# A pairwise-interaction tower on one Trainium2 core: quads' own products in three units, and the halves of the products added in other places

## The chip, the cores and the metric

One core of a Trainium2 chip runs the whole program. The metric is the device time of one execution in microseconds (us), the median of the runs shown.

## What is computed

A batch of 2048 rows has 32 ids each. Every id picks a row of 64 numbers out of its field's table. For each of the 496 pairs of fields (x before y) the two embeddings are joined by a 64x64 matrix of the pair; the 496 numbers and 16 context features go through three dense layers. All is float32.

```python
e = jnp.stack([tbl_0[ids[:, 0]], ..., tbl_31[ids[:, 31]]], axis=1)   # 2048 x 32 x 64
pw = jnp.einsum('bpi,pij->bpj', e[:, ids_x, :], w)                   # 496 pairs
z = jnp.einsum('bpj,bpj->bp', pw, e[:, ids_y, :])
h = jnp.concatenate([z, dense_ctx], axis=1)                          # 2048 x 512
h = jnp.maximum(h @ W_top1 + b_top1, 0.0)
h = jnp.maximum(h @ W_top2 + b_top2, 0.0)
y = h @ W_top3
```

## The kernel before

The batch is cut into 4 tiles of 512 rows. Two fields are a duo (m), two duos a quad (q). Each engine runs its own program; all of them walk through one list, `EVENTS`, that fixes the order by hand, and they meet at semaphores.

**GpSimd** gathers. A duo of a tile needs 8 indirect DMAs (line 233: 128 rows of one field each) into one of 6 slots of `emb`. A slot is free when the duo that lay in it has been transposed; `ahead(n)` lets the first 10 duos of all be gathered only two duos ahead, the others of tile 0 three, later ones six. From round 10 of tile 0 on at most four gathers are issued in a round.

**TensorE** transposes a duo into the PSUM bank `x_ps` (line 312), so that the 64 numbers of each of its two fields lie on 64 partitions. ScalarE copies it into one of 8 slots of `e_t` (line 431) and, in quarters of 32 partitions, into `quad_t` (line 442), where one tile holds half of the numbers of all four fields of a quad.

A **unit** is a pair of matmuls (lines 332 and 333), one on the upper and one on the lower half of the array, that multiply a source field by the matrices of four (or two) pairs. VectorE multiplies the result by `quad_t` or `e_t` (line 419), and writes `prod`. A low unit and its high unit give the two halves of the same four pairs: their products have to be added. The pairs inside a quad are made in other units: "duo" units for the pairs of two neighbouring duos, and "twin" units that hold the two pairs inside these duos and leave half of their columns unused. A tile has 128 units, 16 of them duo and twin. Four units are a **round**: two low units and their two high ones, or with duos and twins among them. Units run at most 3 ahead of VectorE (`MAIN`).

A round's products are summed over the partitions by **reducing** matmuls into `z_ps` (line 355), three rounds later (`PAST`). Each of the 8 matmuls of a round writes one of four strips of 32 partitions, so that four run at once. In a **folded** round GpSimd first adds the high half of `prod` to the low half by an accumulating DMA (line 245, 1 MB), and four matmuls do. `FOLDS` names 20 rounds of tiles 0 to 2 and 21 of tile 3, 81 in all; rounds with a duo unit can't be folded. GpSimd issues a round's fold behind the gathers of this round, on the same queue.

After 8 rounds ScalarE copies `z_ps` into `z_sb` and SP loads context rows into it. The dense layers of a tile run in 7 **MLP steps** (line 386) spread over the next tile, ahead of rounds 6, 10, 14, 18, 22, 26 and 30; those of the last tile run at the end. `DUO_ROUNDS` does the same with transposes: one for every two rounds, from nine rounds ahead of its tile on. SP loads the units' weights, 512 KB for two rounds, 16 rounds ahead.

Of the kernel before, what the change touches and what calls it, by code (L numbers as in the profile page):

```python
# [7 lines left out]
P = 128  # L8
TILE = 512
TILES = BATCH // TILE  # L10
SUBS = TILE // P
DUOS, QUADS = FIELDS // 2, FIELDS // 4
HALF, BLOCK = EMBED // 2, 32
# [3 lines left out]
GATHERS = 16 * 2 * SUBS  # L17


def ahead(n):  # L20

    return 2 if n < 10 else 3 if n < DUOS else G_SLOTS


def pair_index(i, j):
    return i * (FIELDS - 1) - i * (i - 1) // 2 + j - i - 1
# [5 lines left out]

def order_pieces():
    pieces = []
    for m in range(DUOS - 1, 1, -1):
        if m % 2 == 0:
            pieces.append(("duo", m, m + 1))
        pieces += [("low", m, q) for q in range(QUADS - 1, m // 2, -1)]
    pieces.insert(len(pieces) - 2, ("duo", 0, 1))
    return pieces + [("low", m, q) for q in range(QUADS - 1, 0, -1) for m in (1, 0)]  # L40


SECOND = {"duo": "twin", "low": "high"}
PIECES = order_pieces()
ROUND = 4
ROUNDS = 2 * len(PIECES) // ROUND
UNITS = []
for _r in range(ROUNDS):
    _two = PIECES[2 * _r:2 * _r + 2]
    UNITS += _two + [(SECOND[_k], _a, _b) for _k, _a, _b in _two]  # L50
NUNIT = len(UNITS)


def duos_of(u):
    kind, m, q = UNITS[u]
    return (m, q) if kind in ("duo", "twin") else (m, 2 * q, 2 * q + 1)


def moved_of(u):
    kind, m, q = UNITS[u]  # L60
    return (m, q) if kind in ("duo", "twin") else (m,)


FIRST_OF_DUO = [min(u for u in range(NUNIT) if m in duos_of(u)) for m in range(DUOS)]
FINAL_OF_DUO = [max(u for u in range(NUNIT) if m in moved_of(u)) for m in range(DUOS)]
FIRST_OF_QUAD = [min((u for u, (k, _, q) in enumerate(UNITS) if k == "low" and q == Q), default=-1) for Q in range(QUADS)]
FINAL_OF_QUAD = [max((u for u, (k, _, q) in enumerate(UNITS) if k == "high" and q == Q), default=-1) for Q in range(QUADS)]
ROUNDS_KT = ROUNDS // KTILES
W_SLOTS, W_PART = 64, 8
W_PARTS = W_SLOTS // W_PART  # L70
MAIN = 3
P_SLOTS = 16
PAST = 3
LAG = 4
E_SLOTS = 8
Q_SLOTS = 8
G_SLOTS = 6
FULL = [r for r in range(ROUNDS) if all(PIECES[2 * r + h][0] == "low" for h in range(2))]
# [3 lines left out]
POOL_GATHERS = 4  # L82


def z_row(u, x, n):

    r, p = divmod(u, ROUND)
    kt, rr = divmod(r, ROUNDS_KT)
    return kt * P + 32 * (2 * (p % 2) + x) + 4 * rr + n + (2 if UNITS[u][0] == "twin" else 0)


def w1_rows():
    rows, ctx = [0] * (KTILES * P), 0
    for u, (kind, m, q) in enumerate(UNITS):
        for x in range(2):
            for n in range(4 if kind in ("low", "high") else 2):
                if kind == "twin" and n == x:
                    rows[z_row(u, x, n)] = PAIRS + ctx
                    ctx += 1
                elif kind == "twin":  # L100
                    k = q if x == 0 else m
                    rows[z_row(u, x, n)] = pair_index(2 * k, 2 * k + 1)
                else:
                    rows[z_row(u, x, n)] = pair_index(2 * m + x, 2 * q + n if kind == "duo" else 4 * q + n)
    return rows


W1_ROWS = w1_rows()
CTX_ROWS = [[(z % P, W1_ROWS[z] - PAIRS) for z in range(kt * P, kt * P + P) if W1_ROWS[z] >= PAIRS] for kt in range(KTILES)]

DUO_ROUNDS = (-9, -7, -5, -3, -1, 1, 3, 5, 7, 9, 11, 13, 15, 17, 19, 21)
MLP_ROUNDS = (6, 10, 14, 18, 22, 26, 30)


def order_events():

    due = {}
    for t in range(TILES):  # L120
        for j, r in enumerate(DUO_ROUNDS):
            m = DUOS - 1 - j
            at = t * NUNIT + ROUND * r if t else min(FIRST_OF_DUO[m] - (j > 6), ROUND * (r + 1) if j > 12 else NUNIT)
            due.setdefault(at, []).append(("duo", t, m))
        if t:
            for n, r in enumerate(MLP_ROUNDS):
                due.setdefault(t * NUNIT + ROUND * r, []).append(("mlp", t - 1, n))
    ev = []
    for t in range(TILES):
        for u in range(NUNIT):  # L130
            ev += due.get(t * NUNIT + u, [])
            ev.append(("unit", t, u))
            if u % ROUND == LAG - 1:
                r = t * ROUNDS + u // ROUND - PAST
                if r >= 0:
                    ev.append(("reduce", r // ROUNDS, r % ROUNDS))
                    if r % ROUNDS_KT == ROUNDS_KT - 1:
                        ev.append(("z", r // ROUNDS, r % ROUNDS // ROUNDS_KT))
    ev += [("reduce", TILES - 1, ROUNDS - k) for k in range(PAST, 0, -1)] + [("z", TILES - 1, KTILES - 1)]
    return ev + [("mlp", TILES - 1, n) for n in range(MLP_STEPS)]  # L140
# [3 lines left out]
EVICTED = {}  # L144
for _e in EVENTS:
    if _e[0] in ("duo", "mlp"):
        EVICTED[_e] = len(EVICTED) + 1


def dlrm_tower(nc, const, ids, wsrc, w1, w2, w3, b1, b2, ctx_t, tables, out):  # L150
# [4 lines left out]
    with ExitStack() as stack:  # L155
# [10 lines left out]
        idx = sb("idx", [P, TILES, FIELDS * SUBS], I32)  # L166
        emb = sb("emb", [P, G_SLOTS, SUBS, P])
        e_t = sb("e_t", [P, E_SLOTS, TILE])
        quad_t = sb("quad_t", [P, Q_SLOTS, 2, TILE])
        w_sb = sb("w_sb", [P, W_SLOTS, P])  # L170
        prod = sb("prod", [P, 2 * P_SLOTS, TILE])
        y_sb = sb("y_sb", [1, TILE])
        z_sb = sb("z_sb", [P, 2, KTILES, TILE])
        h1 = sb("h1", [P, HID1 // P, TILE])
        h2 = sb("h2", [P, HID2 // P, TILE])
# [6 lines left out]
        main_ps = stack.enter_context(nc.psum_tensor("main_ps", [P, 2 * MAIN, TILE], F32))  # L182
        z_ps = stack.enter_context(nc.psum_tensor("z_ps", [P, TILE], F32))
        x_ps = stack.enter_context(nc.psum_tensor("x_ps", [P, TILE], F32))

        const_in = sem("const_in")
        mlp_in = sem("mlp_in")
        ctx_in = sem("ctx_in")
        idx_in = [sem("idx_first"), sem("idx_rest")]
        w_in = [sem(f"w_in{k}") for k in range(W_PARTS)]  # L190
        gathered = [sem(f"gathered{s}") for s in range(G_SLOTS)]
        transposed = sem("transposed")
        kept = sem("kept")
        evicted = sem("evicted")
        mains = sem("mains")
        products = sem("products")
        dma_folded = [sem(f"dma_folded{k}") for k in range(4)]
        reduced = sem("reduced")
# [15 lines left out]
        def mlp_bank(t, n):  # L214
            return main_ps[:, n, :] if t == TILES - 1 and n < 2 * MAIN else x_ps[:, :]

        @block.gpsimd
        def _(pool):
# [3 lines left out]
            def gather(n, k):  # L222
                t, m = n // DUOS, DUOS - 1 - n % DUOS
                if n == DUOS and k == 0:
                    pool.wait_ge(idx_in[1], 16)
                    pool.nop(nofuse=True)
                if n >= ahead(n) and k == 0:

                    pool.wait_ge(transposed, n - ahead(n) + 1)
                    pool.nop(nofuse=True)  # L230
                odd, s = divmod(k, SUBS)
                f = 2 * m + odd
                pool.indirect_dma_start(  # L233
                    out=emb[:, n % G_SLOTS, s, odd * EMBED:(odd + 1) * EMBED], out_offset=None,
                    in_=tables[f], in_offset=bass.IndirectOffsetOnAxis(
                        ap=idx[:, t, f * SUBS + s:f * SUBS + s + 1], axis=0),
                ).then_inc(gathered[n % G_SLOTS], 16)

            def fold(t, r):
                n = FOLDS.index((t, r))  # L240
                s = 2 * ((NUNIT * t + ROUND * r) % P_SLOTS)

                pool.wait_ge(products, NUNIT * t + ROUND * (r + 1))
# [4 lines left out]
            todo = [(n, k) for n in range(TILES * DUOS) for k in range(2 * SUBS)]  # L248
            seen = 0
            for kind, t, n in EVENTS:  # L250
                if kind == "duo":
                    seen = duo_number(t, n) + 1
                elif kind == "unit" and n % ROUND == ROUND - 1:
                    paced = t > 0 or n > 10 * ROUND
                    room = len([g for g in todo if g[0] < seen + ahead(g[0])])
                    for _ in range(min(room, POOL_GATHERS) if paced else room):
                        gather(*todo.pop(0))
                    if (t, n // ROUND) in FOLDS:
# [5 lines left out]
            for s in range(G_SLOTS):  # L264
                pool.wait_ge(gathered[s], GATHERS * (TILES * DUOS // G_SLOTS))
# [265 lines left out]
```

## Time and profile before

| | |
|---|---|
| median of 3 runs | 859.3 us (859.05 to 859.55) |
| span of the profiled execution, first to last instruction | 856.9 us |
| TensorE busy | 782.8 us, 91% of the span |
| VectorE busy | 592.4 us, 69% |
| GpSimd busy | 574.1 us, 67% |
| ScalarE busy | 195.7 us, 23% |
| mean granted clock of TensorE | 0.980 of full speed |

The profiled execution has no other time than its span. Busy time counts a matmul to its modelled end, and matmuls overlap: their pitch, the distance from start to start, says more than their length. GpSimd's busy time is that of issuing DMAs, not of their transfer; between two gathers it shows 0.3 us of idle time that belongs to issuing. The chain of waits is followed back from the last instruction, at each step to what released it.

### The profile page before, as it was taken

How to read it: one execution, taken by the hardware profiler on the slowest of the kernel's cores; microseconds unless marked ns; L12 is line 12 of the kernel's file. 1: busy time of each engine (PE TensorE's matmuls, PEld its weight loads, DVE VectorE, ACT ScalarE, POOL GpSimd, SP SyncE). 2: the span in 40 equal slices, each digit the busy share in tenths (PEclk: the TensorE clock that was granted, in tenths of full speed). 3: DMA queues.
4: the chain of work that ended last, by engine and by line, in shares of the span. 5: the costliest groups of instructions: out<-in, count | busy, mean ns of one | idle time of the engine just before them, and what ended most of it. 6: DMA issues, size and time to landing. Idle time of an engine off the chain costs nothing.

```text
span 856.9 us, 10445 instructions
## 1 busy us (share of the span) xinstructions
PE 782.8 (91%) x3912; PEld 287.9 (34%) x3912; DVE 592.4 (69%) x512; ACT 195.7 (23%) x333; POOL 574.1 (67%) x597
## 2 busy tenths in 40 slices
PE   0467739998989999999999999999999999999998
PEld 0122213333333333333333333333333333333333
DVE  0145528977877768868689677877788677887750
ACT  1222202131222132311322222311322223200002
POOL 6777775778777777777787777777777777710100
PEclk9969969999999999999999999999999999999999
DMA  4524539969797887888697986888786988994820
GB/s 131 203 52 100 122 78 197 218 156 200 167 199 166 182 187 158 191 181 173 152 203 157 204 182 139 196 184 182 140 204 161 200 195 189 193 187 92 167 56 0
DMA packets 38601, 138.07 MB, mean 161 GB/s; under 512 B 11092, under 2 KB 11476, under 8 KB 28056
## 3 DMA queue, kind: packets, MB, share of 16 engines
q0 software_dynamic: 28048, 101.75, 60.3%
q1 hardware_dynamic: 10504, 35.67, 12.2%
q8 instruction: 31, 0.51, 0.2%
q14 instruction: 18, 0.15, 0.1%
HBM read 52.43 MB, written 0.01 MB: 61 GB/s over the span
## 4 chain that ended last, share of the span: by engine, by line
PE 76%; POOL 13%; issue 5%; DMA 5%; DVE 1%; ACT 0%; POOLq 0%; DVEq 0%
PE main_ps L332 44%; PE z_ps L355 17%; POOL emb L233 12%; PE x_ps L386 8%; PE x_ps L312 4%; DMA prod<-prod 4%; PE main_ps L386 2%; POOL prod L245 1%; DMA emb<-in_tbl,idx 1%; DVE prod L419 1%; PE main_ps L333 1%; ACT quad_t L442 0%; DMA idx<-in_ids 0%; ACT y_sb L465 0%; POOLq L230 0%
## 5 line engine op out<-in xcount | busy, mean ns | idle before, releaser
L419 DVE TENSOR_TENSOR prod<-main_ps,quad_t 128x1024 f32<-128x1024 f32 x448 | 521.8, 1217 | 151.8 <-PE main_ps L333 151.3
L233 POOL DMA_INDIRECT emb<-in_tbl,idx x512 | 494.0, 965 | 165.4 <-issue 149.2
L332 PE MATMUL main_ps<-e_t,w_sb 64*128 64x512 f32 x1024 | 488.6, 617 | 4.1 <-ACT e_t L431 4.1
L333 PE MATMUL main_ps<-e_t,w_sb 64*128 64x512 f32 x1024 | 488.6, 617 | 0.0
L332 PEld LDWEIGHTS main_ps<-e_t,w_sb 64*128 64x128 f32 x1024 | 185.0, 191 | 260.8 <-issue 184.3
L355 PE MATMUL z_ps<-prod,const_sb 128*32 128x512 f32 x1400 | 177.4, 604 | 28.3 <-DMA prod<-prod 26.1
L333 PEld LDWEIGHTS main_ps<-e_t,w_sb 64*128 64x128 f32 x1024 | 185.0, 191 | 0.0
L419 DVE TENSOR_TENSOR prod<-main_ps,e_t 128x1024 f32<-128x1024 f32 x64 | 78.1, 1220 | 83.8 <-PE main_ps L333 83.8
L442 ACT ACTIVATE quad_t<-x_ps 32x512 f32<-32x512 f32 x224 | 131.2, 586 | 2.7
L245 POOL DMA_DIRECT2D prod<-prod x81 | 80.0, 993 | 74.0 <-DVE prod L419 69.3
L431 ACT ACTIVATE e_t<-x_ps 128x512 f32<-128x512 f32 x64 | 38.2, 597 | 400.0 <-PE x_ps L312 400.0
L355 PEld LDWEIGHTS z_ps<-prod,const_sb 128*32 128x32 f32 x1400 | 33.1, 109 | 153.4 <-DVE prod L419 84.5
L312 PE MATMUL x_ps<-const_sb,emb 128*128 128x128 f32 x256 | 43.5, 294 | 39.5 <-DMA emb<-in_tbl,idx 39.3
L312 PEld LDWEIGHTS x_ps<-const_sb,emb 128*128 128x128 f32 x256 | 27.8, 144 | 93.3 <-issue 62.0
L386 PE MATMUL x_ps<-z_sb,w_sb 128*128 128x512 f32 x96 | 44.4, 605 | 0.0
L450 ACT ACTIVATE z_sb<-z_ps 128x512 f32<-128x512 f32 x16 | 9.6, 597 | 90.4 <-PE z_ps L355 90.4
L386 PE MATMUL x_ps<-h,w_sb 128*128 128x512 f32 (+1 forms) x64 | 29.7, 602 | 0.0
L386 PEld LDWEIGHTS x_ps<-z_sb,w_sb 128*128 128x128 f32 x96 | 17.2, 189 | 27.3 <-issue 27.3
L458 ACT ACTIVATE h<-x_ps,b_sb 128x512 f32<-128x512 f32 x12 | 8.2, 687 | 69.9 <-PE x_ps L386 69.9
L461 ACT ACTIVATE h<-x_ps,b_sb 128x512 f32<-128x512 f32 x6 | 4.1, 687 | 56.1 <-PE x_ps L386 56.1
L386 PEld LDWEIGHTS x_ps<-h,w_sb 128*128 128x128 f32 (+1 forms) x64 | 9.8, 163 | 19.2 <-issue 18.4
L386 PE MATMUL main_ps<-z_sb,w_sb 128*128 128x512 f32 x32 | 14.0, 595 | 0.0
(11 smaller groups left out, 24.3 us busy)
## 6 DMA issues: line engine op xcount, KB each, us to landing
prod<-prod POOLq DMA_DIRECT2D x81, 1024.0 KB
w_sb<-in_w SPq DMA_DIRECT2D x65, 512.0 KB, 5.8
emb<-in_tbl,idx POOLq DMA_INDIRECT x512
w_sb<-in_w SPq DMA_DIRECT2D x1, 1024.0 KB, 11.9
z_sb<-in_ctx SPq DMA_DIRECT2D x64, 2.0 KB
idx<-in_ids SPq DMA_DIRECT2D x1, 192.0 KB, 9.6
const_sb<-in_const SPq DMA_DIRECT2D x1, 125.0 KB, 2.2
idx<-in_ids SPq DMA_DIRECT2D x1, 64.0 KB, 1.9
```

What stands on the lines that cost most here:

```text
L233: pool.indirect_dma_start(out=emb[:, n % G_SLOTS, s, odd * EMBED:(odd + 1) * EMBED], out_offset=None, in_=tables[f], in_offset=bass.Indire ...
L245: pool.dma_start(prod[:, s:s + 4, :].rearrange("p a n -> p (a n)"), prod[:, s + 4:s + 8, :].rearrange("p a n -> p (a n)"), accum_op=ALU.ad ...
L312: last = nc.tensor.transpose(x_ps[:, s * P:(s + 1) * P], emb[:, n % G_SLOTS, s, :], ident)
L332: nc.tensor.matmul(main_ps[:, slot, :], w_sb[LOW, u % W_SLOTS, :], even[LOW, 0, :], start=True, stop=True)
L333: nc.tensor.matmul(main_ps[:, slot + 1, :], w_sb[UP, u % W_SLOTS, :], odd[UP, 0, :], start=True, stop=True)\
L355: last = nc.tensor.matmul(z_ps[32 * g:32 * g + 32, :], lhs, prod[:, slot + x, :], start=(rr == 0 and p < 2), stop=(rr == ROUNDS_KT - 1 and ...
L386: last = nc.tensor.matmul(dst, lhs, x[:, k, :], start=(k == 0), stop=(k == depth - 1))
L419: nc.vector.tensor_tensor(prod[:, s:s + 2, :], main_ps[:, slot:slot + 2, :], e_q, ALU.mult)\
L431: last = nc.scalar.activation(e_duo(t, m)[:, 0, :], x_ps[:, :], ACT.Copy)
L442: last = nc.scalar.activation(quad_t[to:to + BLOCK, quad_slot(t, q), h, :], x_ps[rows:rows + HALF, :], ACT.Copy)
L450: nc.scalar.activation(z_sb[:, t % 2, kt, :], z_ps[:, :], ACT.Copy).then_inc(z_out, 1)
L458: ins = nc.scalar.activation(h1[:, n, :], bank[:, :], ACT.Relu, bias=b1_sb[:, n:n + 1])
```

## The change

It rewrites the plan of the work; the sizes of the tiles stay (all four are 512 rows wide, the code could also take 256).

- The pairs inside two neighbouring quads, 12 in all, come from three "star" units in place of four. A star unit takes its two source fields from two duos, and its products need operands that no slot of `e_t` holds: ScalarE makes them by four copies of 64x512 a quad, an event "mix", three or two rounds ahead of the star's round (four more slots of `e_t`). Star rounds stand at places 2, 7, 18 and 29 of a tile; their last strips are reduced by two matmuls, so a star round has three units and six reducing matmuls. A tile has 124 units. The other 28 rounds have only low and high units, so all of them could be folded.
- Tile 0 has no folded round. In tiles 1 to 3 DMA folds 14, 18 and 16 rounds (48, before 81).
- In tiles 1 to 3 VectorE itself adds the halves of six rounds each (5, 9, 13, 17, 21 and 25, each just ahead of an MLP step): one addition of 128x2048 behind the round's last product.
- GpSimd gathers six duos ahead from the start, and has no wait for products in rounds that it doesn't fold. In tile 0 its gathers of a round are not limited; from tile 1 on they are four a round.
- The first unit of tile 0 comes behind four transposed duos, not two. The order of ids in memory changes, and context rows are loaded in pairs.

The diff, cut to its core:

```diff
-def order_pieces():
...
+def order_groups():
+    low = []
+    for m in range(13, 1, -1):
+        low += [(m, q) for q in range(QUADS - 1, m // 2, -1)]
+    low += [(m, q) for q in range(QUADS - 1, 0, -1) for m in (1, 0)]
+    groups = [("low", low[k:k + 2]) for k in range(0, len(low), 2)]
+    for at, q in ((2, 7), (7, 5), (18, 3), (29, 1)):
+        groups.insert(at, ("star", (q, q - 1)))
+    return groups
...
+def star_units(qa, qb):
+
+    a, b = [4 * qa + k for k in range(4)], [4 * qb + k for k in range(4)]
+    return [((a[2], (a[0], a[1])), (a[1], (a[0], a[3]))),
+            ((b[0], (b[2], b[3])), (b[1], (b[0], b[3]))),
+            ((b[2], (b[1], b[3])), (a[3], (a[0], a[2])))]
...
-FOLDS = [(t, r) for t in range(TILES) for r in FULL if (t == TILES - 1 or r not in (9, 17, 25, 29)) and (t < TILES - 1 or r < ROUNDS - 3)]
...
+V_FOLDS = [(t, r) for t in MLP_AT for r in (n - 1 for n in MLP_AT[t]) if foldable(t, r)]
+UNFOLDED = {0: range(32), 1: (0, 1, 2, 3, 4, 6, 11, 19, 27), 2: (3, 11, 19, 27), 3: (3, 11, 19, 27, 30, 31)}
+FOLDS = [(t, r) for t, r in ROUNDS if foldable(t, r) and r not in UNFOLDED[t] and (t, r) not in V_FOLDS]
...
-                if n >= ahead(n) and k == 0:
+                if BEFORE[n] >= 0 and k == 0:
 
-                    pool.wait_ge(transposed, n - ahead(n) + 1)
+                    pool.wait_ge(transposed, BEFORE[n] + 1)
...
+                elif kind == "end":
+                    room = len([g for g in todo if BEFORE[g[0]] < seen])
+                    for _ in range(min(room, POOL_GATHERS) if a >= NGROUP else room):
+                        gather(*todo.pop(0))
+                    if ROUNDS[a] in FOLDS:
+                        fold(a)
...
+                folded = (t, r) in FOLDS or (t, r) in V_FOLDS
+                if (t, r) in V_FOLDS:
+                    pe.wait_ge(v_folded, V_FOLDS.index((t, r)) + 1)
...
+                if (t, r) in V_FOLDS and n + 1 == STEP0[G + 1]:
+
+                    dve.wait_ge(products, n + 1)
+                    a = prod_tile(G, 0, 0)
+                    nc.vector.tensor_tensor(prod[:, a:a + 4, :], prod[:, a:a + 4, :], prod[:, a + 4:a + 8, :], ALU.add).then_inc(v_folded, 1)
...
+            def mix_quad(t, q):
+                first, pair = q % 2 == 1, q if q % 2 else q + 1
+                act.wait_ge(evicted, EVICTED["duo", t, 2 * q])
...
+                a, b = e_duo(t, 2 * q), e_duo(t, 2 * q + 1)
+                one, other = (mix(t, 0), mix(t, 3)) if first else (mix(t, 1), mix(t, 2))
+                nc.scalar.activation(one[LOW, :], a[LOW, :], ACT.Copy)
+                nc.scalar.activation(one[UP, :], b[UP, :], ACT.Copy)
...
```

## Rows read from the trace of the kernel before

**Rows 1.** The page's slices: busy tenths of TensorE and GpSimd, TensorE's granted clock

```profile
PE   0467739998989999999999999999999999999998
...
POOL 6777775778777777777787777777777777710100
...
PEclk9969969999999999999999999999999999999999
```

**Rows 2.** Windows: length, busy time of PE, PEld, DVE, ACT, POOL; clock, DMA share, GB/s

```profile
30.00:290.00 260.00, 215.67 (x1088) 78.57 (x1088) 175.05 (x151) 63.27 (x110) 195.92 (x203) 0.93 0.67 147
488.00:680.00 192.00, 192.00 (x986) 70.81 (x984) 148.46 (x129) 48.57 (x83) 144.34 (x149) 1.00 0.80 177
```

**Rows 3.** The page's costliest groups: VectorE's products, unit products, reductions, ScalarE's quarter copies

```profile
L419 DVE TENSOR_TENSOR prod<-main_ps,quad_t 128x1024 f32<-128x1024 f32 x448 | 521.8, 1217 | 151.8 <-PE main_ps L333 151.3
...
L332 PE MATMUL main_ps<-e_t,w_sb 64*128 64x512 f32 x1024 | 488.6, 617 | 4.1 <-ACT e_t L431 4.1
...
L355 PE MATMUL z_ps<-prod,const_sb 128*32 128x512 f32 x1400 | 177.4, 604 | 28.3 <-DMA prod<-prod 26.1
...
L442 ACT ACTIVATE quad_t<-x_ps 32x512 f32<-32x512 f32 x224 | 131.2, 586 | 2.7
```

**Rows 4.** The chain of waits in order of time: start, length, what; reductions and MLP

```profile
158.38 0.99 PE z_ps L355 x8
...
163.01 0.99 PE z_ps L355 x8
...
290.55 3.63 PE x_ps L386 x8
...
328.07 1.00 PE z_ps L355 x8
...
481.89 3.63 PE x_ps L386 x8
...
673.23 3.63 PE x_ps L386 x8
...
720.60 1.85 PE z_ps L355 x16
```

**Rows 5.** GpSimd's timeline: start, length, instruction; gathers (L233) and folds (L245)

```profile
7.63 0.94 POOL L233 DMA_INDIRECT emb<-in_tbl,idx  x1 [0.30 <-issue]
...
72.54 0.94 POOL L233 DMA_INDIRECT emb<-in_tbl,idx  x1 [0.30 <-issue]
...
194.79 1.00 POOL L245 DMA_DIRECT2D prod<-prod  x1
...
200.93 1.01 POOL L245 DMA_DIRECT2D prod<-prod  x1
```

**Rows 6.** TensorE's timeline: a transpose, two reductions that waited, passes of products

```profile
86.09 0.66 PE L312 MATMUL x_ps<-const_sb,emb 128*128 128x128 f32 x4 [1.28 <-DMA emb<-in_tbl,idx]
...
103.19 1.42 PE L355 MATMUL z_ps<-prod,const_sb 128*32 128x512 f32 x8 [4.47 <-DMA prod<-prod]
...
123.33 1.94 PE L355 MATMUL z_ps<-prod,const_sb 128*32 128x512 f32 x8 [13.79 <-DMA prod<-prod]
...
355.44 0.59 PE L332 MATMUL main_ps<-e_t,w_sb 64*128 64x512 f32 x1
...
357.15 0.59 PE L332 MATMUL main_ps<-e_t,w_sb 64*128 64x512 f32 x1
```

**Rows 7.** The chain of waits again: folds on their way

```profile
127.48 13.71 DMA prod<-prod
...
200.93 8.67 DMA prod<-prod
```

**Rows 8.** VectorE's timeline around an MLP step

```profile
368.70 4.62 DVE L419 TENSOR_TENSOR prod<-main_ps,quad_t 128x1024 f32<-128x1024 f32 x4 [3.64 <-PE main_ps L333]
```

More of the change, by code:

```diff
@@ L8 @@
 P = 128
-TILE = 512
-TILES = BATCH // TILE
-SUBS = TILE // P
+FULL, HALF = 512, 256
+WIDTHS = (FULL,) * 4
+TILES = len(WIDTHS)
+FIRST_COL = [sum(WIDTHS[:t]) for t in range(TILES)]
 DUOS, QUADS = FIELDS // 2, FIELDS // 4
-HALF, BLOCK = EMBED // 2, 32
+PART, BLOCK = EMBED // 2, 32
 PAIRS = FIELDS * (FIELDS - 1) // 2
@@ L16 @@
 MLP_STEPS = HID1 // P + HID2 // P + 1
-GATHERS = 16 * 2 * SUBS
-def ahead(n):
-    return 2 if n < 10 else 3 if n < DUOS else G_SLOTS
 def pair_index(i, j):
+    i, j = min(i, j), max(i, j)
     return i * (FIELDS - 1) - i * (i - 1) // 2 + j - i - 1
-def order_pieces():
[L34 to L40, printed above, removed]
@@ L43 @@
[L43 to L64, printed above, removed]
@@ new lines, with sources @@
+ROUND0 = [sum(rounds_of(k) for k in range(t)) for t in range(TILES + 1)]
+ROUNDS = [(t, r) for t in range(TILES) for r in range(rounds_of(t))]
+STEP0 = [0]
+for _t, _r in ROUNDS:
+    STEP0.append(STEP0[-1] + len(steps_of(_t, _r)))
+STEPS = [(g, k) for g, (t, r) in enumerate(ROUNDS) for k in range(len(steps_of(t, r)))]
+ROUNDS_KT = 8
+Z_TILES = [rounds_of(t) // ROUNDS_KT for t in range(TILES)]
+Z0 = [sum(Z_TILES[:t]) for t in range(TILES + 1)]
+def sources(g, p):
+    kind, what = GROUPS[g]
+    if kind == "low":
+        return (what[p % 2][0],)
+    return tuple(side[0] // 2 for side in star_units(*what)[p])
@@ L69 @@
+STAR_GROUP = {what[0]: g for g, (kind, what) in enumerate(GROUPS) if kind == "star"}
+FINAL_STAR = [{q: max(n for n, g, ps in tile_steps(t) if g == STAR_GROUP[q]) for q in STAR_GROUP} for t in range(TILES)]
 W_SLOTS, W_PART = 64, 8
 W_PARTS = W_SLOTS // W_PART
+PARTS_TILE = NGROUP * SLOTS4 // W_PART
 MAIN = 3
-P_SLOTS = 16
+P_ROUNDS = 4
 PAST = 3
-LAG = 4
-E_SLOTS = 8
+E_SLOTS, MIX_SLOTS = 8, 4
 Q_SLOTS = 8
-G_SLOTS = 6
-FULL = [r for r in range(ROUNDS) if all(PIECES[2 * r + h][0] == "low" for h in range(2))]
@@ L108, with foldable @@
[L108 to L112, printed above, removed]
+G_HALVES = 12
+def foldable(t, r):
+    return all(GROUPS[g][0] == "low" for g in groups_of(t, r))
+MLP_AT = {t: (6, 10, 14, 18, 22, 26, 30) for t in range(1, TILES)}
+V_FOLDS = [(t, r) for t in MLP_AT for r in (n - 1 for n in MLP_AT[t]) if foldable(t, r)]
@@ L125, in order_events @@
         if t:
-            for n, r in enumerate(MLP_ROUNDS):
-                due.setdefault(t * NUNIT + ROUND * r, []).append(("mlp", t - 1, n))
+            for n, r in enumerate(MLP_AT[t]):
+                put(STEP0[ROUND0[t] + r] + (2 if WIDTHS[t] == HALF else 0), ("mlp", t - 1, n))
     ev = []
[L129 to L138, printed above, removed]
@@ L139, in order_events @@
-    ev += [("reduce", TILES - 1, ROUNDS - k) for k in range(PAST, 0, -1)] + [("z", TILES - 1, KTILES - 1)]
+    for G, (t, r) in enumerate(ROUNDS):
+        for k in range(len(steps_of(t, r))):
+            ev += due.get(STEP0[G] + k, [])
+            ev.append(("step", G, k))
+        ev.append(("end", G, 0))
+        if G >= PAST:
+            ev.append(("reduce", G - PAST, 0))
+            pt, pr = ROUNDS[G - PAST]
+            if pr % ROUNDS_KT == ROUNDS_KT - 1:
+                ev.append(("z", pt, pr // ROUNDS_KT))
@@ L147, with duo_number, gathers @@
         EVICTED[_e] = len(EVICTED) + 1
+    elif _e[0] == "mix":
+        MIXED[_e] = len(MIXED) + 1
+def duo_number(t, m):
+    return DUOS * t + DUOS - 1 - m
+def gathers(t):
+    return 2 * WIDTHS[t] // P
+PLACE, BEFORE, GATHERED = [], [], []
+_place, _held, _count = 0, [-1] * G_HALVES, [0] * G_HALVES
+for _n in range(TILES * DUOS):
+    _wide = WIDTHS[_n // DUOS] // HALF
+    _h = _place % G_HALVES
+    PLACE.append(_h)
+    BEFORE.append(max(_held[_h:_h + _wide]))
+    _held[_h:_h + _wide] = [_n] * _wide
+    _count[_h] += 16 * gathers(_n // DUOS)
+    GATHERED.append(_count[_h])
+    _place += _wide
+POOL_GATHERS = 4
 def dlrm_tower(nc, const, ids, wsrc, w1, w2, w3, b1, b2, ctx_t, tables, out):
@@ new lines, in main_products @@
+                if n >= MAIN:
+                    pe.wait_ge(products, n - MAIN + 1)
+                slot = 2 * (n % MAIN)
+                for h, p in enumerate(ps):
+                    kind, what = GROUPS[g]
+                    u = (NGROUP * SLOTS4 * t + SLOTS4 * g + p) % W_SLOTS
+                    if kind == "low":
+                        low = up = what[p % 2][0]
+                    else:
+                        low, up = (side[0] // 2 for side in star_units(*what)[p])
+                    c = slice(HALF * h, HALF * h + WIDTHS[t])
+                    nc.tensor.matmul(main_ps[:, slot, c], w_sb[LOW, u, :], e_duo(t, low)[LOW, :], start=True, stop=True)
+                    last = nc.tensor.matmul(main_ps[:, slot + 1, c], w_sb[UP, u, :], e_duo(t, up)[UP, :], start=True, stop=True)
@@ new lines, in main_products, with reduce_round @@
+                last.then_inc(mains, 1)
+            def reduce_round(G):
+                t, r = ROUNDS[G]
+                k, rr = divmod(r, ROUNDS_KT)
+                if rr == 0 and Z0[t] + k > 0:
+                    pe.wait_ge(z_out, Z0[t] + k)
+                pe.wait_ge(products, STEP0[G + 1])
+                folded = (t, r) in FOLDS or (t, r) in V_FOLDS
+                if (t, r) in V_FOLDS:
+                    pe.wait_ge(v_folded, V_FOLDS.index((t, r)) + 1)
+                elif folded:
@@ new lines, in reduce_round @@
+                if len(set(kinds)) == 1:
+                    spans = [(kinds[0], slice(0, FULL))]
+                else:
+                    spans = [(kind, slice(HALF * c, HALF * c + HALF)) for c, kind in enumerate(kinds)]
+                todo = []
+                for p in range(2 if folded else 4):
+                    for kind, c in spans:
+                        if kind == "low" or p < 3:
+                            todo += [(p, x, kind, c) for x in range(2)]
+                for i, (p, x, kind, c) in enumerate(todo):
+                    q = 2 * (p % 2) + x
+                    if kind == "low":
+                        lhs = sel_quad[:, 28 - 4 * rr:60 - 4 * rr]
+                    else:
+                        s = 2 * rr + (p >= 2)
+                        lhs = sel_duo[:, 30 - 2 * s:62 - 2 * s]
+                    final = not any(2 * (pp % 2) + xx == q for pp, xx, _, _ in todo[i + 1:])
+                    last = nc.tensor.matmul(z_ps[32 * q:32 * q + 32, c], lhs, prod[:, prod_tile(G, p, x), c],
+                                            start=(rr == 0 and p < 2), stop=(rr == ROUNDS_KT - 1 and final))
@@ L367, in mlp @@
                 if t == TILES - 1:
[L368 to L381 removed]
+                    pe.wait_ge(products, STEP0[-1])
```

491 lines of the change are left out of this document (287 added, 204 removed).

## Prediction

> **What bounds the kernel now.** I read the page's slices first [rows 1]. TensorE is at 9 tenths from the seventh slice on; before that it is at 3 to 7, while GpSimd stands at 6 or 7 all the time. So there are two stages. The table of windows says how different they are [rows 2]: between 30 and 290 us TensorE is busy for 215.7 of 260 us, between 488 and 680 for all of 192. In the first stage TensorE waits, afterwards TensorE's own work is the time. The groups by line [rows 3] name that work: the unit products at L332 and L333 (1024 instructions each, which run side by side), then the reductions at L355. VectorE's products are hidden under them.
>
> The chain of waits, read in order of time, gives the steady prices [rows 4]. Two reductions of folded rounds start at 158.38 and 163.01: a folded round takes 4.63 us, of which its reduction is 0.99. A reduction that isn't folded takes 1.85, so such a round takes 4.63 + 0.86 = 5.49. A unit is two passes for each half of the array: from 355.44 to 357.15 lie four passes, 1.71 us, so 0.86 us a unit [rows 6]. An MLP step is 3.63. The first MLP steps of tiles 0, 1 and 2 start at 290.55, 481.89 and 673.23, so a steady tile is 191.34: 32 rounds (148.2), 12 of them not folded (10.3), seven MLP steps, the last at half depth (23.6), and what is left over 16 duos, 0.58 for each transpose.
>
> In the first stage GpSimd's timeline shows what TensorE waits for [rows 5]: gathers start every 1.248 us (52 steps from 7.63 to 72.54), 10 us for a duo. And TensorE's timeline shows the folds [rows 6]: it waits 4.47 us at 103.19 and 13.79 us at 123.33 for the DMA that adds halves, and the slice of the second has a granted clock of 6 tenths, a mix of its two levels of 1.2 and 2.4 GHz [rows 1]. A fold lands 8.67 us after its issue, and 13.71 when two are queued [rows 7]. On GpSimd's queue a fold with four gathers takes 200.93 - 194.79 = 6.14 us, so 1.15 for the fold [rows 5].
>
> **The change, part by part.** First the head. Without folds all 32 rounds of tile 0 and rounds 0 to 2 of tile 1 are reduced whole: they cost 5.49 each, 0.86 more for each of the 20 that were folded, but nothing in them waits for a DMA and GpSimd gathers without a break. The first products now need four duos, not two, so TensorE starts later, but up to the eighth duo (transposed at 86.09 [rows 6]) gathers set the time either way. From then on two duos lie two rounds or more apart, over 11 us against 10 for the gathers; where they come closer (rounds 18 to 23) TensorE is already late: round 23 starts at about 190, the gathers of its duo end at 7.63 + 133 x 1.248 = 174. With 1.5 to 2 us behind 86.09 for the eviction and a clock that may be at its lower level, round 5 starts at 88. Up to the first MLP step lie 33 rounds (181.2), less one unit in four star rounds (3.4), with 16 transposes (9.3): 88 + 187 = **275**, where before had 290.55 [rows 4].
>
> But this is not the end of the head, because **GpSimd is late next**. Its program hands out gathers as far as slots are free, so by the end of tile 0 it has queued 27 duos, 216 gathers, and in rounds 1 to 8 of tile 1 four each, 32 more. Only then comes the first fold, that of round 8. 248 gathers without a break end at 7.63 + 245 x 1.2483 - 0.3 = 313.2, and the fold lands 8.67 later [rows 7], at **321.9**. TensorE wants it for the reduction at the end of round 11. In before that lay 37.5 us behind the MLP step (328.07 - 290.55); now two more reductions on the way are whole and a star round is a unit shorter, 38.4, so TensorE is there at 313.4 and waits 8.5 us. All that it won in tile 0 beyond this point is given back, and an error in my 275 doesn't matter as long as it stays below 283.
>
> From this reduction on TensorE's work counts. Before takes 856.9 - 328.07 = 528.8 from there to its end. Removed: ten star rounds to come have 3 units, not 4: 10 x 0.86 = 8.6. Of the rounds reduced from here on, 31 were whole before (8 in tile 1, 12, 11); now 23 are (5, 8, 10), since 18 are added up on VectorE and 48 by DMA, all in tiles 1 to 3: 8 x 0.86 = 6.9. That leaves 513.4. A star round has six reducing matmuls, not eight; the third unit's two use two of four strips and still need both their passes, so I take the full 1.85. Were they to cost half of a set, 16 x 0.43 = 6.9 would be gained; above the whole 1.85 there is nothing to add, it is the same work with less.
>
> Then what GpSimd still lags. The next fold is queued 1.15 + 8 x 1.248 later, lands at 333.0, and TensorE wants it at 331.8, behind one round whose halves VectorE adds and the four units of round 13: 1.3 us of waiting. In four fold rounds in a row (30, 31, 0, 1), GpSimd needs 6.14 a round and TensorE 4.63 to 5.2; for the two such places I allow 1 us each. Sum: 321.9 + 513.4 + 3.3 = 838.6 for the span. The profiled span lies 2.4 us below the median of the runs, so **841 us**.
>
> What I cost at nothing. ScalarE's copies for the stars: 8 x 4 a tile, at 0.586 for the nearest row [rows 3] 19 us a tile, on an engine that is busy for 49 of 192 us [rows 2]; they are due two rounds, 11 us, before their star, and a transpose waits only for the duo's own eviction. With the cover gone each star would wait 2.4 us. VectorE's 18 additions: no row shows one with both operands in SBUF. A product of 1024 columns takes 1.22 [rows 3], four in a row 4.62 [rows 8]; an addition has 2048 columns, so I take 2.3, between 1.2 and 4.6. Each stands in front of an MLP step, where VectorE was idle for 3.64 us [rows 8]; at the upper end 18 x 1.0 = 17 us would show. Behind the addition wait only the next products, and TensorE is in its MLP step then. SP's context loads are half as many and wait as before. GpSimd's waits in rounds without a fold go too; they were short, as its queue is full.
>
> One page of the Trainium skill speaks against the additions. "SBUF — State Buffer", section "Who interferes with whom", says that a VectorE instruction with two SBUF inputs contends with a GpSimd instruction that reads SBUF, and that the second to issue blocks until the first ends, but not with one that only writes. No row of before shows a VectorE instruction with two SBUF inputs. By it the sum would stay at 841 if gathers only write, and be that of the third rival if they read their indices there.
>
> **The rivals.** *TensorE alone.* The fold lands in time, and the head counts in full: 275 + 38.4 + 513.4 + 2.4 = 829. It speaks for it that DMA has less to move in tile 0; against it, the 248 gathers need their 1.248 each in every row.
> *Late folds throughout.* A fold takes 13.7, as two together did [rows 7]: 326.9 + 513.4 + 2.4 = 843, and with 13.9 us between a folded round and its reduction every lag of GpSimd reaches TensorE, 3 us or so in each run of folds: 851. Against it: 48 folds, not 81, share the queue.
> *VectorE's additions hold GpSimd.* Place: the gathers of tiles 1 to 3; price: 2.3 us an addition, if a gather waits for all of it. GpSimd's queue up to its last gathers, which fall into round 10 of tile 3, is 3.6 + 512 x 1.248 + 37 folds x 1.15 = 685; 14 additions on the way make it 717.4. That round's fold lands at 726; its reduction stood at 720.60 in before [rows 4], with 136.3 to the end, now 134.6. So 726 + 134.6 + 2.4 = **863**, slower. Without any hold this chain gives 831, so it has 10 us to spare; it makes the kernel slower from 2.2 us an addition on, and with 1 us it ends near 845. Against it: gathers beside VectorE's products are no longer than those ahead of them (0.94 both, but these have one operand in SBUF).
>
> **How the numbers follow.** The forecast at 841 has 0.60, TensorE alone 0.14, late folds 0.11, held gathers 0.10 (of which 0.06 slower, the rest nearer to the forecast or within the bound), and 0.05 are for additions at their upper price, 841 to 858. The range, 828 to 856, takes in the first three and most of the bounds and leaves out the full hold. About 0.2%, 1.7 us, is what a measurement of this kernel can tell from no change: faster 0.88, same 0.05, slower 0.07.
>
> **What would show it.** TensorE at nine tenths from about the fifth slice; gathers without a gap up to 313 and the first accumulating DMA there; one wait of TensorE of 8 us for that DMA near 313 to 322 and none above 2 us behind it; MLP steps of tiles 1 and 2 about 185 apart; additions of about 2.3 us inside VectorE's gaps. I'm wrong if gathers beside the additions grow by over a microsecond, if TensorE waits for products behind an addition or for ScalarE's copies, or if the gathers of tile 0 have gaps of their own.

## The result, and the profile after

The changed kernel takes 857.5 us (median of 13 runs, 853.2 to 859.6) against 859.3 before: a ratio of 0.9975, with a 95% interval of 0.9963 to 0.9987. That is 16.5 us above the forecast of 841, and above the range. The profiled execution has a span of 857.1 us; the forecast's was 838.6.

The page's slices answer to [rows 1]. The head is what was forecast: TensorE is at 9 tenths from the fifth slice on. But slices 15 and 16 fall to 6 and 8, with a granted clock of 8, and single slices of 8 follow near the borders of the tiles.

```profile
PE   0167999999999968999998999999998999999988
...
POOL 6777777777777777778877788878877881101000
...
PEclk9988999999999988999999999999999999999999
```

The groups answer to [rows 3]. The unit products are shorter by 21 us and the reductions longer by 13, as the counts say. VectorE's additions (L598) take 2.29 us. What wasn't in the sum is in the gathers' mean: 999 ns, where before had 965.

```profile
L348 POOL DMA_INDIRECT emb<-in_tbl,idx x512 | 511.6, 999 | 158.7 <-issue 152.8
L475 PE MATMUL main_ps<-e_t,w_sb 64*128 64x512 f32 x992 | 467.8, 610 | 0.0
...
L510 PE MATMUL z_ps<-prod,const_sb 128*32 128x512 f32 x1456 | 190.4, 605 | 22.2 <-DMA prod<-prod 19.0
...
L598 DVE TENSOR_TENSOR prod<-prod 128x2048 f32<-128x2048 f32 x18 | 41.2, 2292 | 0.6
```

TensorE's timeline: the first MLP step, which answers to 290.55 in [rows 4], and the reductions that waited 0.9 us and more for a fold (start, length; in brackets the idle time ahead). The two put down to VectorE are folds too: the products had been made long before.

```profile
274.64 3.70 PE L544 MATMUL x_ps<-z_sb,w_sb 128*128 128x512 f32 x8
...
324.53 1.93 PE L510 MATMUL z_ps<-prod,const_sb 128*32 128x512 f32 x8 [11.46 <-DMA prod<-prod]
...
460.21 1.07 PE L510 MATMUL z_ps<-prod,const_sb 128*32 128x512 f32 x8 [1.50 <-DMA prod<-prod]
467.46 1.06 PE L510 MATMUL z_ps<-prod,const_sb 128*32 128x512 f32 x8 [1.97 <-DMA prod<-prod]
...
623.66 1.06 PE L510 MATMUL z_ps<-prod,const_sb 128*32 128x512 f32 x8 [1.36 <-DMA prod<-prod]
...
651.55 1.06 PE L510 MATMUL z_ps<-prod,const_sb 128*32 128x512 f32 x8 [0.98 <-DMA prod<-prod]
657.90 1.06 PE L510 MATMUL z_ps<-prod,const_sb 128*32 128x512 f32 x8 [1.07 <-DVE prod L582]
664.77 1.07 PE L510 MATMUL z_ps<-prod,const_sb 128*32 128x512 f32 x8 [2.16 <-DVE prod L582]
```

GpSimd's and VectorE's timelines side by side. An addition starts at 274.99 and ends at 277.28; the gather that started 0.30 us behind it ends at 278.10, 0.82 after the addition. The next pair is the same: addition to 302.31, gather to 303.13. A fold issued within an addition (363.03) keeps its 1.01 us. The first fold is issued at 316.89, where 313.2 was forecast.

```profile
274.05 0.94 POOL L348 DMA_INDIRECT emb<-in_tbl,idx  x1 [0.30 <-issue]
275.29 2.81 POOL L348 DMA_INDIRECT emb<-in_tbl,idx  x1 [0.30 <-issue]
...
299.67 0.95 POOL L348 DMA_INDIRECT emb<-in_tbl,idx  x1 [0.30 <-issue]
300.93 2.20 POOL L348 DMA_INDIRECT emb<-in_tbl,idx  x1 [0.30 <-issue]
...
316.89 1.01 POOL L359 DMA_DIRECT2D prod<-prod  x1
...
363.03 1.01 POOL L359 DMA_DIRECT2D prod<-prod  x1
```

```profile
274.99 2.29 DVE L598 TENSOR_TENSOR prod<-prod 128x2048 f32<-128x2048 f32 x1
...
300.02 2.29 DVE L598 TENSOR_TENSOR prod<-prod 128x2048 f32<-128x2048 f32 x1
...
362.86 2.29 DVE L598 TENSOR_TENSOR prod<-prod 128x2048 f32<-128x2048 f32 x1
```

The end of the chain of waits. Behind the last reductions TensorE now waits for ScalarE's copy of z and for the context rows that SP loads into it, 2.4 us, and its matmuls then take 22.54 us, at a granted clock of 0.82 of full speed from 830.5 to 840; before's chain has them at 20.80, right behind the reductions, at 1.00.

```profile
822.01 6.19 PE z_ps L510 x48
...
828.22 0.61 ACT z_sb L652
...
829.12 1.33 DMA z_sb<-in_ctx
...
830.54 22.54 PE main_ps L544 x48
```

```profile
825.95 6.14 PE z_ps L355 x56
832.09 20.80 PE main_ps L386 x48
```

Measured between the starts of neighbouring reductions, and less what their rounds take by [rows 4], TensorE loses 27.3 us from tile 0's first rounds to the end of tile 3: 0.6 in the head, 11.5 at the first fold, 2.1 right behind it, where the clock had fallen, and 13.1 in eleven places after that. This measure, good to some 0.5 us, is used below as "time lost". The windows around the first fold (ahead of the last three numbers the busy times, then granted clock, DMA share, GB/s):

```profile
313.00:325.00 12.00, 0.54 (x6) 0.23 (x8) 2.17 (x2) 0.00 (x0) 9.26 (x11) 0.59 0.71 153
325.00:335.00 10.00, 10.00 (x46) 3.60 (x40) 5.61 (x5) 2.02 (x4) 7.87 (x9) 0.80 0.61 120
```

TensorE had been idle for 11.46 us when it started at 324.53. The granted clock of these windows, 0.59 and 0.80 of full speed, is a mix of its two levels, 1.2 and 2.4 GHz. It fell again behind the waits at 460.21 and 467.46: it was 0.89 from 465 to 480, and 1.7 of the 13.1 us were lost there in a round that waited for nothing.

### The profile page after: what moved, and what is told of

It reads as the page before. It is cut to its first block and busy times, and to the rows that moved or that the text cites. A ratio compares the mean times of both kernels' runs of the same rounds, so it can differ in the third digit from the quotient of the medians.

```text
span 857.1 us, 10074 instructions
## 1 busy us (share of the span) xinstructions
PE 777.4 (91%) x3904; PEld 284.5 (33%) x3904; DVE 614.4 (72%) x514; ACT 276.0 (32%) x461; POOL 558.9 (65%) x564
## 5 line engine op out<-in xcount | busy, mean ns | idle before, releaser
L348 POOL DMA_INDIRECT emb<-in_tbl,idx x512 | 511.6, 999 | 158.7 <-issue 152.8
L475 PE MATMUL main_ps<-e_t,w_sb 64*128 64x512 f32 x992 | 467.8, 610 | 0.0
L476 PE MATMUL main_ps<-e_t,w_sb 64*128 64x512 f32 x992 | 467.8, 610 | 0.0
L475 PEld LDWEIGHTS main_ps<-e_t,w_sb 64*128 64x128 f32 x992 | 176.8, 188 | 245.7 <-issue 175.1
L510 PE MATMUL z_ps<-prod,const_sb 128*32 128x512 f32 x1456 | 190.4, 605 | 22.2 <-DMA prod<-prod 19.0
L476 PEld LDWEIGHTS main_ps<-e_t,w_sb 64*128 64x128 f32 x992 | 176.8, 188 | 0.0
L359 POOL DMA_DIRECT2D prod<-prod x48 | 47.1, 981 | 92.1 <-DVE prod L582 92.0
L510 PEld LDWEIGHTS z_ps<-prod,const_sb 128*32 128x32 f32 x1456 | 36.6, 109 | 157.9 <-DVE prod L582 72.2
L575 DVE TENSOR_TENSOR prod<-main_ps,e_t 128x1024 f32<-128x1024 f32 x48 | 55.9, 1217 | 15.6 <-PE main_ps L476 15.4
L598 DVE TENSOR_TENSOR prod<-prod 128x2048 f32<-128x2048 f32 x18 | 41.2, 2292 | 0.6
L544 PEld LDWEIGHTS x_ps<-z_sb,w_sb 128*128 128x128 f32 x96 | 17.2, 189 | 27.3 <-issue 27.3
L637 ACT ACTIVATE e_t<-e_t 64x512 f32<-64x512 f32 x32 | 20.1, 628 | 0.7
```

Of the source, the lines that this page charges most:

```text
L348: pool.indirect_dma_start(out=emb[:, PLACE[n] + s // 2, s % 2, odd * EMBED:(odd + 1) * EMBED], out_offset=None, in_=tables[f], in_offset=b ...
L359: pool.dma_start(prod[:, s:s + 4, :].rearrange("p a n -> p (a n)"), prod[:, s + 4:s + 8, :].rearrange("p a n -> p (a n)"), accum_op=ALU.ad ...
L475: nc.tensor.matmul(main_ps[:, slot, c], w_sb[LOW, u, :], e_duo(t, low)[LOW, :], start=True, stop=True)
L476: last = nc.tensor.matmul(main_ps[:, slot + 1, c], w_sb[UP, u, :], e_duo(t, up)[UP, :], start=True, stop=True)
L510: last = nc.tensor.matmul(z_ps[32 * q:32 * q + 32, c], lhs, prod[:, prod_tile(G, p, x), c], start=(rr == 0 and p < 2), stop=(rr == ROUNDS_ ...
L544: last = nc.tensor.matmul(dst, lhs, rhs, start=(k == 0), stop=(k == depth - 1))
```

## The experiments

Every run was timed against the kernel before on the same chip; before lay at 858.9 to 859.2 in all of them.

**The second operand.** Are the long gathers held by the additions, and does that cost time? The same work for VectorE, with one operand in SBUF:

```diff
-                    nc.vector.tensor_tensor(prod[:, a:a + 4, :], prod[:, a:a + 4, :], prod[:, a + 4:a + 8, :], ALU.add).then_inc(v_folded, 1)
+                    nc.vector.tensor_reduce(sums[:, :], prod[:, a + 4:a + 8, :].rearrange("p a n -> p (a n)"), mybir.AxisListType.X, ALU.add).then_inc(v_folded, 1)
```

> The changed kernel with each of VectorE's 18 additions replaced by a sum over the same high halves (2048 numbers a partition, one operand in SBUF instead of two), so the halves are left out of the result in these rounds. VectorE works as long, TensorE and GpSimd issue the same. Theory H (an addition with two SBUF operands holds a gather of GpSimd until it ends; the trace of the changed kernel has 14 gathers of 1.4 to 3.1 us beside additions, 22.9 us more than 14 of 0.94): no gather above 1.1 us, the first fold is issued at 313 and not 317, TensorE's waits for folds fall from 25 us to about 12, and the time from 857.5 to about 845. Rival V (VectorE's 18 x 2.3 us of extra work delay the products and so the folds): gathers may be shorter, the time stays within 2 us of 857.5. Rival D (the DMA of a fold itself takes longer than I had put in): the same, 857.

849.7 us, ratio 0.9897 (0.9881 to 0.9914), 7.9 below the changed kernel. From the run's groups and from the timelines of GpSimd and TensorE:

```profile
L349 POOL DMA_INDIRECT emb<-in_tbl,idx x512 | 489.0, 955 | 158.7 <-issue 151.5
```

```profile
313.27 1.01 POOL L360 DMA_DIRECT2D prod<-prod  x1
```

```profile
322.61 1.93 PE L511 MATMUL z_ps<-prod,const_sb 128*32 128x512 f32 x8 [9.27 <-DMA prod<-prod]
```

The gathers are back at 0.955, the first fold is issued at 313.27, and the time lost falls from 27.3 to 18.2. So the hold is real, and it goes with the second operand in SBUF, not with VectorE's time: the rivals V and D are out for this part. (The sum also writes one number a partition where the addition writes 2048. But VectorE's products write 1024 numbers and read one operand in SBUF, and the gathers of this run, most of them beside products, take 0.955 in the mean.) By time lost it is 9 us, not the 13 that I expected, and 18.2 us are still lost. Of the 10.5 us between the two profiled spans, 1.6 lie behind the last reductions, where this run's clock did not fall (1.00 from 821.8 to 834); no hold is in that part.

**No additions.** The 18 rounds reduced whole, by an empty list `V_FOLDS` and the same `FOLDS`.

> The changed kernel without VectorE's additions: the 18 rounds are reduced whole by TensorE, eight matmuls each. TensorE has 18 x 0.86 = 15.4 us more to do, GpSimd's gathers are held by nothing. Theory H: the holds (13 us of TensorE's waits for folds) are won back and paid for by 15.4: about 857, no change, with waits after the first fold near zero. Rival V: the additions cost TensorE nothing by way of GpSimd, so taking them away adds the full 15.4: 873.

862.7 us, 1.0034 (1.0021 to 1.0047): 5.2 above the changed kernel, between the two theories and nearer to H. The time lost is 16.5, so 10.8 us are won back for 15.4 of added reductions. My expectation that the later waits go was wrong: 4.2 us remain at the borders of the tiles, without any addition in the kernel.

**The additions by DMA.** The same 18 rounds added to `FOLDS` instead.

> The changed kernel with the 18 rounds that VectorE adds up folded by DMA like the others (66 folds). GpSimd's gathers are held by nothing (22.9 us less), but it issues 14 more folds up to its last gather (14 x 1.15 = 16 us) and the DMA queues move 18 MB more. Theory H and O: GpSimd's load is nearly the same, the first fold comes three rounds earlier and waits longer (14 us), the others wait as before: 855 to 860. Rival V (VectorE's additions relieve GpSimd of real work): 865 or above.

855.3 us, 0.9957 (0.9945 to 0.9970), if anything less than with VectorE. Its gathers are at 0.96, its 66 folds are issued in 64 us and not 47, and the first wait is 14.43, three rounds earlier. In this kernel VectorE's additions relieve GpSimd of nothing: 14 of them lengthen gathers by 22.9 us, and the folds in their place cost 14 x 1.15 = 16.

**A later first fold.**

```diff
-UNFOLDED = {0: range(32), 1: (0, 1, 2, 3, 4, 6, 11, 19, 27), 2: (3, 11, 19, 27), 3: (3, 11, 19, 27, 30, 31)}
+UNFOLDED = {0: range(32), 1: (0, 1, 2, 3, 4, 6, 8, 10, 11, 12, 19, 27), 2: (3, 11, 19, 27), 3: (3, 11, 19, 27, 30, 31)}
```

> The changed kernel with three more rounds of tile 1 not folded (8, 10 and 12), so that GpSimd reaches its first fold, that of round 14, with less of a lag. TensorE has 3 x 0.86 = 2.6 us more, GpSimd 3 x 1.15 = 3.5 less. Theory G (from its first gather to its last, in round 10 of tile 3, GpSimd's queue never rests, and its length sets the end): the 11.5 us wait shrinks to about 6 and moves to round 14, but the time falls by only about 3.5, to 854, as waits in tiles 2 and 3 stay. Rival W (the wait at the first fold is a cost of its own): 11.5 + 2.1 - 6 - 2.6 = 5 and more, and the waits in tiles 2 and 3 are smaller: 852 or below.

855.5 us, 0.9961 (0.9946 to 0.9975), an interval that overlaps the changed kernel's. The wait moves to round 14 and is 6.78 us, and the time lost is 20.4 from tile 1 on and 21 in all, 6 less for 2.6 of added reductions. That is nearer to theory G's 854 than to the 852 or below of its rival. It isn't proof of G, as the next run shows.

**The order in GpSimd's queue.** One line: gathers are handed out three duos ahead of TensorE, not six.

```diff
-                    room = len([g for g in todo if BEFORE[g[0]] < seen])
+                    room = len([g for g in todo if g[0] < seen + 3])
```

> The changed kernel with one line of GpSimd's program changed: at a round's end it is handed gathers only as far as three duos ahead of TensorE, not six. So 224 gathers stand ahead of the first fold, not 248, and as many fewer lie ahead of every later fold; all 512 are issued, only later. Theory O (the order in GpSimd's queue: folds stand behind gathers that nobody needs yet): the first fold is issued some 24 x 1.25 = 30 us earlier, behind round 8's products, TensorE's waits for folds fall from 25 us to under 10, time 841. Theory G (the length of GpSimd's queue up to its last gather sets the end, whatever the order): the first wait goes, later waits grow, 853 or above. Rival S: gathers come too late for TensorE's transposes, which then wait in tiles 1 to 3: 860 or above.

840.6 us, 0.9787 (0.9771 to 0.9804): 16.9 below the changed kernel. From the timelines of GpSimd (the first fold) and TensorE (its reduction), and the group of the reductions:

```profile
295.22 0.97 POOL L359 DMA_DIRECT2D prod<-prod  x1 [11.03 <-DVE prod L582]
```

```profile
312.84 1.07 PE L510 MATMUL z_ps<-prod,const_sb 128*32 128x512 f32 x8
```

```profile
L510 PE MATMUL z_ps<-prod,const_sb 128*32 128x512 f32 x1456 | 189.5, 603 | 8.0 <-DMA prod<-prod 5.9
```

GpSimd now waits 11.03 us for the first fold's products; in the changed kernel the finished products waited for GpSimd. The fold is issued 21.7 us earlier. Its reduction waits for nothing, and the time lost is 9.1. The same 512 gathers, the same 48 folds and nearly the same held gathers (15 for 14; 1001 ns in the mean of all) are in the queue; only the order differs. So theory G falls: the length of the queue isn't the bound. Six duos ahead, GpSimd issues 24 gathers between 285.9 and 316.9 whose duos TensorE transposes some 60 us later (at 346.6, 356.4 and 369.1), while a fold that it wants at 313 stands behind them.

**Part of the change alone.** The kernel before without the folds of tile 0, and with its own pacing of gathers.

```diff
-FOLDS = [(t, r) for t in range(TILES) for r in FULL if (t == TILES - 1 or r not in (9, 17, 25, 29)) and (t < TILES - 1 or r < ROUNDS - 3)]
+FOLDS = [(t, r) for t in range(1, TILES) for r in FULL if (t == TILES - 1 or r not in (9, 17, 25, 29)) and (t < TILES - 1 or r < ROUNDS - 3)]
```

> The kernel before, with one part of the change alone: no folds in tile 0 (20 rounds more reduced whole); its gathers stay as they were, two or three duos ahead in tile 0 and four a round. Theory O: the head becomes as short as in the changed kernel (first MLP step near 275, before 290.6), and as 192 gathers stand ahead of the first fold of tile 1, not 248, GpSimd has no lag there: no wait for folds, 859.3 - 16 to 20 = 840 to 843. Theory G: GpSimd's queue is as long as in the changed kernel and catches TensorE up later, with waits for folds in tiles 2 and 3: 850 or above.

842.4 us, 0.9814 (0.9798 to 0.9831). The first MLP step starts at 273.88, as in the changed kernel, and no reduction waits for a fold in the whole run (its group and the step in TensorE's timeline):

```profile
L355 PE MATMUL z_ps<-prod,const_sb 128*32 128x512 f32 x1560 | 193.3, 600 | 0.0
```

```profile
273.88 3.70 PE L386 MATMUL x_ps<-z_sb,w_sb 128*128 128x512 f32 x8
```

So this part alone brings 16.6 us, and all other parts of the change together took 15 of them away again.

**The last step.** The tail, by a semaphore of its own for the last context rows:

```diff
                         if n == 0 and k == 0:
-                            pe.wait_ge(z_out, Z0[t + 1])
+                            pe.wait_ge(z_out, Z0[t + 1] - 1)
+                        if n == 0 and k == KTILES - 1:
+                            pe.wait_ge(z_out, Z0[t + 1])
+                            pe.wait_ge(ctx_last, 16 * 2 * (t + 1))
```

> The changed kernel with the first MLP step of a tile as in the kernel before: it waits for the last fourth of z and its context rows only ahead of its last matmul, not ahead of its first. In the changed kernel the last star round (29) puts context rows into the last fourth, and from the last reduction's end to the end of the span lie 28.9 us, 24.8 in before. Theory T (those 4.1 us are the wait for ScalarE's copy, the context DMA and the lower clock behind it): the first step's matmuls start right behind the reductions, 25 to 26 us to the end, time 854. Rival: the wait only moves to the last matmul of the step, as the DMA takes as long: 2 us less at most, 856.

852.6 us, 0.9929 (0.9912 to 0.9945), 4.9 below the changed kernel. TensorE's timeline: the step starts behind the reductions, and 24.8 us follow them, as in before.

```profile
819.87 6.20 PE L511 MATMUL z_ps<-prod,const_sb 128*32 128x512 f32 x52
826.00 14.00 PE L548 MATMUL main_ps<-z_sb,w_sb 128*128 128x512 f32 x32
```

**What a hold costs where GpSimd isn't late.** `three_ahead` with the one-operand sums.

> The run three_ahead with VectorE's 18 additions replaced by sums over the high halves (one operand in SBUF; the halves are left out of the result in these rounds). It asks what the held gathers cost where GpSimd isn't late. Theory L (a held gather costs time only as far as GpSimd's lag reaches a fold that TensorE waits for): gathers fall to 0.95 us as before, but TensorE's waits only from 9.1 to about 6.5, time 838, against 8 us won by the same edit in the changed kernel. Rival: each hold costs its length wherever it lies, and the same 8 us are won: 833.

836.1 us, 0.9743 (0.9727 to 0.9760): 4.5 below `three_ahead`, between the two. In the traces the time lost falls by only 2.2, from 9.1 to 6.9, as theory L had it. Of the 4.6 us between the two spans, 1.8 lie behind the last reductions, where no gather is left: the granted clock there was 0.78 in `three_ahead` (812.3 to 820) and 1.00 in this run (809.4 to 820). How much of the rest is due to the holds is open.

**Four folds in a row.** `three_ahead` with round 0 of tiles 2 and 3 reduced whole.

> The run three_ahead with round 0 of tiles 2 and 3 reduced whole, so that no four folded rounds (30, 31, 0, 1) follow each other. Theory F (in such a row the DMA engines are full, their share is 1.02 there, and a fold lands 10.6 us after its issue and not 8.3 to 8.7): TensorE's waits at rounds 0 and 1 of tiles 2 and 3, 6.0 us in all, fall to about 1, and TensorE has 2 x 0.86 = 1.7 more to do: 3 to 4 us less, 837. Rival (GpSimd's lag alone makes these folds late): round 1 waits as before, 1.9 and 1.2 us, and the time falls by 1 at most: 840.

837.0 us, 0.9743 (0.9727 to 0.9760), 3.6 less. The windows at the border of tiles 1 and 2 of `three_ahead` and then of this run; ahead of the speed are TensorE's granted clock and the DMA share:

```profile
430.00:440.00 10.00, 10.00 (x56) 3.81 (x56) 8.55 (x9) 6.60 (x11) 7.88 (x9) 1.00 1.02 220
440.00:450.00 10.00, 8.98 (x48) 3.19 (x48) 9.12 (x9) 5.07 (x9) 8.18 (x9) 1.00 1.02 236
450.00:460.00 10.00, 7.46 (x42) 2.94 (x44) 5.69 (x5) 2.01 (x4) 7.56 (x9) 1.00 0.74 179
```

```profile
430.00:440.00 10.00, 10.00 (x52) 3.77 (x56) 8.54 (x8) 6.29 (x11) 7.88 (x9) 1.00 1.04 227
440.00:450.00 10.00, 10.00 (x64) 3.53 (x56) 9.12 (x9) 5.40 (x9) 7.88 (x9) 1.00 0.75 184
450.00:460.00 10.00, 10.00 (x60) 3.77 (x54) 8.53 (x8) 4.79 (x9) 7.56 (x9) 1.00 0.55 124
```

GpSimd is as busy in both (7.9 us of 10). With four folds in a row the DMA engines stay full for 20 us and TensorE waits; with one fold fewer it is busy throughout, and the waits at both borders are gone. So the row of four is what they come from. That the full DMA engines alone make them, as theory F says, is not shown: one fold fewer also shortens GpSimd's queue. The fold of round 1 of tiles 2 and 3 is issued 4.6 and 5.8 us behind its products in `three_ahead`, 3.4 and 1.5 here. And in `three_ahead` the folds of rounds 0 and 1 land 10.2 and 10.6 us after their issue at the first border, but 9.3 and 9.0 at the second, at the same DMA share of 1.02. The profiled execution is the slowest of the four (838.8): in it the fold of round 26 of tile 2 comes 2.81 us late.

**All mended.** The three edits together, with rounds 4 and 6 of tile 1 and its rounds 0 and 1 folded again.

> The changed kernel with gathers three duos ahead, the last tile's first MLP step begun ahead of its last fourth of z (as in the run last_step_early), rounds 0, 1, 2 (star, whole anyway), 4 and 6 of tile 1 folded now that GpSimd isn't late, and round 0 of tiles 2 and 3 reduced whole, so that no four folds follow each other there. Theory O: 841 as three_ahead, less 4.9 for the last step, less 4 x 0.86 = 3.4 for the folds, less some 3 for the waits at the tiles' borders: 830. Theory G: 848 or above.

831.5 us, 0.9690 (0.9674 to 0.9706): the best of all, 3.1% below before. Its slices stay at nine tenths from the fifth to the last but one:

```profile
PE   0167999999999999999999999999999999999998
...
PEclk9989999999999999999999999999999999999999
```

## Why the prediction was wrong

The sum is short by 18.5 us of span (857.1 against 838.6). The steps that failed are GpSimd's lag, put at 3.3 us, the additions, put at nothing, and the tail, not looked at. Step by step:

- *The head* held: the first MLP step at 274.64, where I had 275. So did the units and the reductions: the first MLP steps of tiles 1 and 2 are 191.0 apart, and about 184.3 without the waits between them, where I had about 185.
- *GpSimd is late next* held in its mechanism: 248 gathers ahead of the first fold, which would be issued at 313.2, and was at 313.27 in `one_operand`, where nothing held them. With the holds it was at 316.89, and the wait was 11.46, not 8.5: 3.0 us, of which 2.2 are the holds (`one_operand` waits 9.27).
- *The clock behind this wait* was not in the sum. The reduction at 324.53 took 1.93 us and not 1.07, and 2.1 us went before the clock was back (0.59 and 0.80 in the windows above).
- *What GpSimd still lags*, at 3.3 us, was mis-sized: 13.1 were lost behind the first fold. Where no gather is held (`one_operand`) 6.7 are left, all at the borders of the tiles with their rows of four folds. I allowed 1 us for each of these rows, by GpSimd's pitch alone, with a fold at 8.67 us; the row of four keeps the DMA engines full, at a share of 1.02, and the folds in it landed up to 10.6 us after their issue (`three_ahead`). [rows 7] had shown 13.71 for two together, and I used it for a rival only.
- *What I cost at nothing*, the additions. Their length was right (2.29 for 2.3), and TensorE waits for none of them. But each that still had gathers beside it held one until it had ended, 14 gathers by 22.9 us together, 1.6 each: the first of the signs that I had named for being wrong. The third rival had this mechanism at 0.10 and at 2.3 us. Its chain with 22.9 in place of 32, and with the tail, gives 858, but for the wrong reason: `three_ahead` has the same holds and the same queue and takes 840.6. By time lost the holds cost 9.1 us with gathers six duos ahead and 2.2 with three, so most of their price is that gathers that weren't needed yet stood ahead of folds that were; in timed runs it is 7.9 and 4.5, part of it the clock in the tail. The rule of the Trainium skill that I weighed, "SBUF — State Buffer", section "Who interferes with whom", is that a VectorE instruction with two SBUF inputs contends with a GpSimd instruction that reads SBUF and not with one that only writes it. The trace agrees with it if a gather's instruction reads its list of indices, which lies in SBUF, and a fold's reads nothing there: gathers are held, and the fold issued at 363.03 in the middle of an addition (362.86 to 365.15) took 1.01 us. What either instruction reads, no run shows. And the hold went one way: the addition at 300.02 began 0.35 us into a gather (299.67 to 300.62) and still took 2.29.
- *The tail* I didn't look at, though the diff has it: with a star round at place 29 the last fourth of z gets context rows, and the first MLP step waits for all of z. 4.1 us in the trace, 4.9 in the timed run without it.

Together 3.0 + 2.1 + 9.8 + 4.1, less 0.4 in the head, is 18.6. Not settled is how the 9.8 (13.1 less the 3.3 that I had) split between holds and the rows of four at each place. The runs with one cause removed give 9.1 for all holds, of which 2.2 lie in the wait for the first fold and 0.6 in the clock behind it; in rounds 0 and 1 of tiles 2 and 3 6.7 are left in `one_operand`, 6.0 in `three_ahead` and 4.2 in `no_adds`.

## What to carry to other kernels

GpSimd's queue carries both gathers, which can come early, and folds, which have a deadline, and issues them in the order in which the program lists them. So list them in the order in which they are needed: here handing out 24 gathers too early cost 16.9 us, as much as the best part of the change brought (16.6). Moving work from one engine to another need not unload the first: here 14 additions on VectorE lengthened GpSimd's gathers by 22.9 us, where folds in their place cost 16, and the gathers' mean in the profile (999 ns for 965) shows it at once. And read the last fourth of the last tile in a diff: whatever is added there lies bare.

## What was not expected of the hardware

An addition with both operands in SBUF held a gather on GpSimd in all 14 cases of the changed kernel where a gather began within one, from 0.09 to 1.86 us behind the addition's start: each ended 0.8 to 0.9 us after the addition. Folds issued within an addition were not held (363.03, 1.01 us), and a gather that had begun before an addition held neither itself nor the addition (299.67 and 300.02). In `late_first_fold` a gather that began 0.04 us behind an addition (325.44 after 325.40) was not held either, 0.95 us, and the addition took 2.37 in place of 2.29.

Accumulating DMAs of 1 MB landed 8.3 us after their issue in the median of the changed kernel. In `three_ahead`, at a DMA share of 1.02, those issued at 440.53 and 446.67 were used at 450.75 and 457.24, 10.2 and 10.6 us later; those issued at 631.25 and 637.41, at the same share, took 9.3 and 9.0.
